# Four decoder layers: the attention output projection and its norm moved from a stage of their own into the end of self-attention and the start of cross-attention

**Trace summary.** One profiled execution on the slowest core, in us unless ns is written; L12 is line 12 of the kernel. 1 busy time (PEld: TensorE's weight loads), 2 busy tenths in 40 slices (PEclk: granted clock), 3 DMA queues, 4 the chain that ended last, 5 costly groups with the idle time before them and its releaser, 6 DMA issues. The chain is left out here.

```text
span 1475.2 us, 27360 instructions
## 1 busy us (share of the span) xinstructions
PE 1325.7 (90%) x10905; PEld 809.0 (55%) x10905; DVE 910.4 (62%) x2248; ACT 713.4 (48%) x1564; POOL 156.9 (11%) x216
## 2 busy tenths in 40 slices
PE   4799898889899889998999789978598999997998
PEld 4444464556545455545544544455246677774776
DVE  4668464754578557866686657774543777774333
ACT  2468222232268555865477547843242666663111
POOL 1213000100003120322022202320000000000000
PEclk9999899999999999999999999999897999998999
DMA  3100000200000000000000000001102000000000
GB/s 116 77 11 3 0 1 1 85 21 0 1 22 3 1 21 22 3 2 20 1 24 2 1 21 23 2 1 46 59 1 117 1 1 1 1 1 0 1 1 15
DMA packets 5454, 27.00 MB, mean 18 GB/s; under 512 B 656, under 2 KB 3024, under 8 KB 4560
## 3 DMA queue, kind: packets, MB, share of 16 engines
q1 hardware_dynamic: 5328, 25.26, 4.7%
HBM read 24.73 MB, written 0.52 MB: 17 GB/s over the span
## 5 line engine op out<-in xcount | busy, mean ns | idle before, releaser
L879 DVE TENSOR_REDUCE minus_max<-ps 128x2 f16<-128x1024 f32 (+2 forms) x320 | 252.6, 826 | 70.8 <-PE ps L869 70.5
L1279 ACT ACTIVATE scratch<-ps 128x512 f32<-128x512 f32 (+1 forms) x480 | 231.4, 536 | 61.5 <-PE ps L1178 55.2
L1452 PEld LDWEIGHTS ps<-weights,hidden 128*128 128x128 f32 x1216 | 144.9, 193 | 28.9 <-issue 24.0
L1253 POOL TENSOR_SCALAR_AFFINE_SELECT scratch<-scratch 128x512 f32<-128x512 f32 x160 | 100.0, 637 | 556.9 <-ACT scratch L1279 556.9
L1452 PE MATMUL ps<-weights,hidden 128*128 128x128 f32 x1216 | 145.4, 276 | 3.9 <-DVE hidden L1519 3.9
L1178 PE MATMUL ps<-stacks 32*128 32x512 f16 (+3 forms) x640 | 141.8, 301 | 0.2
L1192 PE MATMUL ps<-scratch,stacks 128*32 128x256 f32 (+2 forms) x1600 | 125.4, 395 | 0.0
L1519 DVE TENSOR_TENSOR hidden<-hidden,ps 128x512 f32<-128x512 f32 x88 | 60.4, 688 | 98.1 <-ACT hidden L1492 97.7
L1492 ACT ACTIVATE hidden<-ps 128x512 f32<-128x512 f32 x88 | 52.5, 597 | 135.4 <-PE ps L1431 135.4
L863 PE MATMUL ps<-stacks 32*128 32x128 f16 (+3 forms) x640 | 98.5, 304 | 5.0 <-DVE scratch L1024 4.1
L1178 PEld LDWEIGHTS ps<-stacks 32*128 32x128 f16 x640 | 44.9, 92 | 101.0 <-ACT scratch L1279 48.4
(11 more groups left out here) (297 smaller groups left out, 2284.3 us busy)
## 6 DMA issues: line engine op xcount, KB each, us to landing
weights<-in_l3f SPq DMA_DIRECT2D x1, 4184.0 KB, 12.6
weights<-in_l1f SPq DMA_DIRECT2D x1, 3076.0 KB, 10.2
weights<-in_l2b SPq DMA_DIRECT2D x4, 768.5 KB, 4.1
weights<-in_l2a SPq DMA_DIRECT2D x4, 707.5 KB, 4.0
weights<-in_l0f SPq DMA_DIRECT2D x1, 2756.0 KB, 9.2
weights<-in_l3x SPq DMA_DIRECT2D x1, 2126.0 KB, 8.1
weights<-in_l0x SPq DMA_DIRECT2D x1, 2114.0 KB, 10.8
weights<-in_l2f SPq DMA_DIRECT2D x1, 1616.5 KB, 6.9
```

The source lines that it names most:

```text
L879: return core.nc.vector.tensor_reduce(core.minus_max[:, u % 2, i, first:first + HROWS + 1:HROWS], banks[:, :, 0:(i + 1) * P], AX.X, ALU.ma ...
L1253: nc.gpsimd.affine_select(diagonal, diagonal, pattern=[[0, HPC], [1, P]], compare_op=ALU.is_ge, fill=0.0, base=0, channel_multiplier=-1).t ...
L1279: nc.scalar.activation(core.head_probs[:, (u % 2) * HPC + k % HPC, at:at + w], ring_bank(place_of_tile(n))[:, 0:w], ACT.Exp, scale=float(H ...
L1452: last = nc.tensor.matmul(ps[:, 4 + h % 2, i * P:(i + 1) * P], core.hidden[:, h % 2, c, i * P:(i + 1) * P], down[:, e * n_chunks + c, :], ...
```

**Timings so far.**

| | before |
|---|---|
| time, median of 3 | 1476.83 us (1470.63 to 1479.0) |
| profiled execution | 1476.93 us, span 1475.2 us |
| PE busy | 1325.7 us (90%) |
| DVE busy | 910.4 us (62%) |
| ACT busy | 713.4 us (48%) |
| POOL busy | 156.9 us (11%) |
| mean granted TensorE clock | 0.973 |

**Reference program.**

```python
h = rmsnorm(x, n1[l])
q, k, v = split(h @ Wqkv[l].T + bqkv[l])            # q, k turned by RoPE
x = x + causal_attention(q, k, v) @ Wo[l].T + bo[l]
h2 = rmsnorm(x, n2[l])
qc = h2 @ Wq_c[l].T
kc, vc = split(memory @ Wkv_c[l].T)
x = x + softmax(qc @ kc.T * scale + mask) @ vc @ Wo_c[l].T
h3 = rmsnorm(x, n3[l])
x = x + (silu(h3 @ Wg[l].T) * (h3 @ Wu[l].T)) @ Wd[l].T
```

**Patch.** In the four layers the stage `attention_output` is gone. The first batch's transposes, product, addition and norm stand in the last self-attention unit, beside the folding; the second batch's stand in steps 0 to 3 of cross-attention, with the turning and normalising of the last unit ahead of them. The bias row is added by GpSimd in unit 1, the value bias by the activation that takes the transposes out of PSUM. Score tiles 4 and 5, the first two of the second batch, are issued in step 3 after the transposes of tile 2, where they were issued in steps 2 and 3. The cross-attentions of the other blocks are as before.

```diff
@@ cross_attention, TensorE @@
+            if tail is not None:
+                tail.all_out(pe)
             scores(0)
+            if tail is not None:
+                tail.turn_raw(pe)
             scores(1)
-            if before is not None:
+            if tail is not None:
+                tail.attended_in(pe)
+                out.turn(pe, 1)
+            elif before is not None:
                 before.turn(pe, 1)
             for n in range(NT + 2):
-                if n + 2 < NT:
+                late = tail is not None and n in (2, 3)
+                if n + 2 < NT and not late:
                     scores(n + 2)
+                if tail is not None and n == 0:
+                    out.product(pe, 1)
                 if 0 <= n - 2 < NT:
                     output(n - 2)
                 if 0 <= n - 1 < NT:
                     turn(n - 1)
+                if late and n == 3:
+                    scores(NTB)
+                    scores(NTB + 1)
+                if tail is not None and n == 1:
+                    out.bank_free(pe, 1)
+                    before.turn(pe, 1)
                 if n == NT and after is not None:
                     after.turn(pe, 0)
@@ cross_attention, ScalarE @@
         def _(act):
-            if before is not None:
+            if before is not None and tail is None:
                 before.root(act, 1)
                 before.scale_by_scalar(act, 1)
...
+                if tail is not None and n == 0:
+                    out.take(act, 1)
+                if tail is not None and n == 1:
+                    before.root(act, 1)
+                    before.scale_by_scalar(act, 1)
...
+                if tail is not None and n == 1:
+                    before.take(act, 1)
@@ cross_attention, VectorE @@
-            if before is not None:
+            if before is not None and tail is None:
                 before.moments(dve, before.half(1))
                 before.scale_by_vector(dve, 1)
...
+                if tail is not None and n == 2:
+                    before.scale_by_vector(dve, 1)
...
+                if tail is not None and n == 0:
+                    tail.normalise(dve)
+                if tail is not None and n == 1:
+                    out.add(dve, 1)
+                    before.moments(dve, before.half(1))
@@ self_attention, TensorE @@
                         if folded and quarter == 0:
+                            attended_in(pe, NC)
+                            out.turn(pe, 0)
                             fold.project(pe)
+                        if folded and quarter == 1:
+                            out.product(pe, 0)
                         if folded and quarter == 3:
+                            out.bank_free(pe, 0)
                             fold.fold_values(pe)
...
-                    if u >= 1 and quarter == 2:
-                        turn_raw(u - 1)
+                    if u >= 1 and quarter == 2 and (u < UNITS or fold is None):
+                        turn_raw(pe, u - 1)
                     if u >= 1 and quarter < 2:
                         values(u - 1, 2 + 2 * quarter)
                     if u < UNITS and quarter == 3:
                         values(u, 0)
-                    if u == UNITS and quarter == 1:
+                    if u == UNITS and quarter == 0 and after is not None:
+                        pe.wait_ge(*evacuated.at(1))
+                        after.turn(pe, 0)
+                    if u == UNITS and quarter == 1 and fold is None:
                         spin(core, 4, ring_bank(0))
@@ self_attention, GpSimd @@
             for u in range(UNITS):
+                if u == 1 and out is not None:
+                    out.rows(pool)
@@ self_attention, ScalarE @@
+                    if u == UNITS - 1 and out is not None:
+                        if k == 3:
+                            out.take(act, 0)
+                        if k == 8:
+                            after.root(act, 0)
+                        if k == 10:
+                            after.scale_by_scalar(act, 0)
+            if after is not None:
+                after.take(act, 0)
             evacuate_raw(act, UNITS - 1)
@@ self_attention, VectorE @@
-                if u == UNITS - 1 and fold is not None:
-                    fold.spread_heads(dve)
                 for quarter in range(QUARTERS):
                     groups = early(u, quarter)
+                    if u == UNITS - 1 and fold is not None:
+                        if quarter == 0:
+                            fold.spread_heads(dve, (0,))
+                        if quarter == 1:
+                            out.add(dve, 0)
+                            after.moments(dve, after.half(0))
+                        if quarter == 2:
+                            after.moments_in(dve, 0)
+                            fold.spread_heads(dve, (1,))
                     if quarter == 3 and u >= 1:
-                        normalise(u - 1)
+                        normalise(dve, u - 1)
                     if groups:
                         maxima(*groups[0])
                     if len(groups) == 2:
                         maxima(*groups[1])
             if fold is not None:
                 fold.evacuate_keys(dve)
+                after.scale_by_vector(dve, 0)
                 fold.evacuate_values(dve)
-            normalise(UNITS - 1)
-
-        def done(engine):
-            engine.wait_ge(*attended_ready.at(UNITS))
+            else:
+                normalise(dve, UNITS - 1)
+
+        def all_out(engine):
             engine.wait_ge(*exp_ready.at(TILES * UNITS))
-            if fold is not None:
-                engine.wait_ge(*evacuated.at(2))
-    return done
+            engine.wait_ge(*evacuated.at(2))
+
+    return Tail(lambda pe: turn_raw(pe, UNITS - 1), lambda dve: normalise(dve, UNITS - 1), all_out,
+                lambda engine: attended_in(engine, UNITS))
@@ new @@
+class Output:
+
+
+    def __init__(self, name, core, wo, resid, rows, bv, banks):
+        self.core, self.wo, self.resid, self.row, self.bv, self.banks = core, wo, resid, rows, bv, banks
+        self.rows_in, self.turned, self.turned_out, self.output_ready, self.added = core.signals(name, 5)
+
+    def rows(self, pool):
+        self.core.nc.gpsimd.tensor_tensor(self.resid, self.resid, self.row.unsqueeze(1).to_broadcast([P, NT, P]),
+                                          ALU.add).then_inc(*self.rows_in.up(1))
+
+    def turn(self, pe, b):
+        core = self.core
+        for i in range(NTB):
+            last = core.nc.tensor.transpose(core.ps[:, self.banks[b], i * P:(i + 1) * P], core.attended[:, b * NTB + i, :],
+                                            core.consts["ident"])
+        last.then_inc(*self.turned.up(1))
+
+    def take(self, act, b):
+        core = self.core
+        act.wait_ge(*self.turned.at(b + 1))
+        core.nc.scalar.activation(core.attended_t[:, b, :], core.ps[:, self.banks[b], :], ACT.Identity,
+                                  bias=self.bv).then_inc(*self.turned_out.up(1))
+
+    def product(self, pe, b):
+        core = self.core
+        pe.wait_ge(*self.turned_out.at(b + 1))
+        for i in range(NTB):
+            last = core.nc.tensor.matmul(core.ps[:, self.banks[b], i * P:(i + 1) * P], core.attended_t[:, b, i * P:(i + 1) * P],
+                                         self.wo, start=True, stop=True)
+        last.then_inc(*self.output_ready.up(1))
+
+    def add(self, dve, b):
+        core = self.core
+        dve.wait_ge(*self.rows_in.at(1))
+        dve.wait_ge(*self.output_ready.at(b + 1))
+        half = self.resid[:, b * NTB:(b + 1) * NTB, :]
+        core.nc.vector.tensor_tensor(half, half, core.ps[:, self.banks[b], :].rearrange("p (n d) -> p n d", d=P),
+                                     ALU.add).then_inc(*self.added.up(1))
+        dve.wait_ge(*self.added.at(b + 1))
+
+    def bank_free(self, engine, b):
+        engine.wait_ge(*self.added.at(b + 1))
@@ build @@
-                attended = self_attention(core, heads, load_b, ContextFold(core, core.ctx_t, w["wk_cross"], w["wv_cross"],
-                                                                          w["wq_cross"], w["wo_cross"]))
-                second = Norm("norm_a", core, z, "rms", 1e-6, w["n2"], banks=(7, 3))
+                fold = ContextFold(core, core.ctx_t, w["wk_cross"], w["wv_cross"], w["wq_cross"], w["wo_cross"])
+                out = Output("output", core, w["wo_t"], z, w["bo"], w["bv"], banks=(0, 7))
+                second = Norm("norm_a", core, z, "rms", 1e-6, w["n2"], banks=(2, 7))
+                tail = self_attention(core, heads, load_b, fold, out, second)
                 third = Norm("norm_b", core, z, "rms", 1e-6, l2b["n3"], squares=range(NT - 1), scalars=(5, 7), load=load_b)
-                attention_output(core, w["wo_t"], z, w["bo"], w["bv"], before=attended, after=second)
-                cross_attention(core, x_t, z, "mask", before=second, after=third)
```

(34 more changed lines are left out.)

**Forecast.** It took a serial chain at the joint, then VectorE pacing cross-attention, as the bound. Per layer 7.4 - 2.7 - 3.0 = 1.7, say 1.8 us, 7 us in four layers, gave 1469.5 us, range 1460 to 1478.

**Effect.** The edit hardly moved the run time (-0.46%).

The changed kernel takes 1468.84 us (median of 20 runs, 1462.21 to 1472.00) against 1476.03 us for the kernel before, measured beside it (median of 20): a ratio of 0.9954, 95% interval 0.9941 to 0.9966. That is 7.2 us less, 1.8 per decoder layer, against 1469.5 us predicted.

What follows compares the result with a forecast made beforehand.

Steps and rivals of the forecast that it cites:

- Main cause: Joint of self- and cross-attention, four layers: moving work off the serial chain brings the first row maximum about 7.4 us earlier.
- The growth of the last self-attention unit: Last self-attention unit: TensorE still pays four transposes and four products (about 0.6 and 1.0 us), growing it about 1.7 us.
- The joint's gain: Joint before cross-attention: first scores at 658.0 instead of 664.75, first row maximum about 7.4 us earlier per layer.
- The held score tiles: Cross-attention loop: fifth score tile, issued behind the third tile's transposes, comes late; VectorE idles about 3.0 us per layer.
- The second batch's work in the loop: VectorE in cross-attention: addition 0.69, moments 1.2, scaling 0.48, waiting about 0.6, less 0.3 saved; 2.7 us given back.
- quicker first score tile: Start of cross-attention: a somewhat quicker first score tile, counted within the 7.4 us gain, without a size of its own.
- The way to slower: Cross-attention loop: second batch's chain stalls VectorE another 2 to 3 us per layer, 1481 us; slower by over 0.5%: 0.08.

**Why the prediction was right.**

The predicted 1469.5 us (1460 to 1478) met 1468.84 us, and so did the direction. The mechanism was the one forecast. That the number came so close is partly luck: per layer 7.4 us were to be gained at the joint (the stretch from the start of the last self-attention unit to the first row maximum of cross-attention), 2.7 to be given back to the second batch's work in the cross-attention loop and 3.0 to late score tiles. At full clock the three terms measured 6.0, 3.05 and 1.6 us, so that a gain put 1.4 us too high was cancelled by a price put 1.4 too high; the net, 1.4 us per layer, is 0.4 below the 1.8 forecast.

- **Main cause, right.** The serial chain between self-attention and cross-attention is taken apart: the first batch's projection and norm run inside the last self-attention unit, the second batch's inside the first steps of cross-attention. Where the clock did not fall before, the stretch from the last unit's start to the first row maximum shrank from 23.62 to 17.60 us, 6.0 us per layer, and the stretch from there to the last addition grew from 24.57 to 29.22, 4.65. The 1.4 us left per layer, 5.5 in four, are most of the 7.2 us measured. That both halves of the move are needed was shown by moving the first batch alone: 1475.5 us, ratio 0.9992 to the kernel before, 12.4 us more than a kernel that differs from it only in having the second batch's half moved too (1463.1 us).
- **The growth of the last self-attention unit, mis-sized.** 1.7 us were forecast from the durations of four transposes and four products. It grew by 2.27 us: the last self-attention score starts 12.87 us after the unit's start, before 10.60. TensorE's wait of 0.59 us for ScalarE's copy between transposes and product was left out.
- **The joint's gain, mis-sized.** 7.4 us earlier were forecast for the first row maximum of each layer, from one layer's rows. In that layer it did come 7.19 us earlier. But that layer was one of two whose TensorE clock had fallen to 1.2 GHz: its first score tile started 2.54 us ahead of the first maximum, in the third layer 1.38 us. In the layers with the full clock 6.02 us were to be had. The Trainium skill (TensorE: Matmul & The Clock Gate, What's actually happening) says that the activity monitor behind the clock gate runs freely and does not reset when a kernel starts, so that the point at which the clock changes varies. The traces agree in so far as the same code was granted 0.50 and 0.58 of the clock in windows of 4 us at the end of the joint in two of four layers and 1.00 in the other two; the monitor itself no run here shows.
- **The held score tiles, mis-sized.** The changed kernel issues the first two score tiles of the second batch only behind the third token tile's transposes. 3.0 us of idle time were forecast for VectorE, and 3.11 us stand ahead of the fifth row maximum. But 3.0 was counted as a net loss. With the two tiles issued in their usual steps the gap shrank by 2.7 us and the following tiles gave back 1.1: the net price of the hold is 1.6 us per layer, and 1.4 against issuing the first of the two right behind the transposes of the second token tile. That last kernel took 1461.0 us, ratio 0.9899, so that the hold took back about half of what the change could have brought.
- **The second batch's work in the loop, slightly mis-sized the other way.** 2.7 us were forecast. The loop grew by 4.65, of which 1.6 is the hold, so 3.05 remain. 2.6 of them lie ahead of the fourth row maximum, where VectorE also waits 0.84 us for the product (0.6 forecast); the last 0.4 come behind it and were not forecast.
- **Missed: the clock.** The prediction counted a quicker first score tile but no difference between layers. In the profiled executions the falls of the clock made layers 1 and 2 before 2.7 and 1.6 us longer than layers 3 and 4, and none of the changed kernel's layers shows such a length. Whether the other 1.7 us of the medians (7.2 - 5.5) come from there is open: the changed kernel was profiled in one of its two quickest executions (granted clock 0.980, where its usual ones had 0.975 and took about 6 us more), and the interval of the ratio, 5.0 to 8.7 us, also holds 5.5.
- **The way to slower did not come.** It had the second batch's chain stall VectorE by 2 to 3 us more per layer, for 1481 us. In the changed kernel VectorE's longest wait in the loop is the one for the held tile, 3.11 us, and the one for the second batch's product is 0.84.

**What to carry over.**

A serial joint between two pipelined stages can be hidden from both sides, but only the work that the neighbouring engine has room for is gained: here VectorE paced the loop of cross-attention, and 4.65 of the 6.0 us gained ahead of it came back as VectorE's work and waits. Before sizing such a gain from one layer, compare the same stretch in all of them, and take the one with the full clock. Before explaining a difference of medians from two traces, compare each traced execution's time and granted clock with those of its kernel's other executions. Where a tile has to be issued late in TensorE's order, try the first place at which its input is ready: issuing two score tiles one step further on cost 1.4 us per layer here.

**What was not expected of the hardware.**

The same reordering, the first two score tiles of the second batch issued behind the third token tile's transposes, costs 1.6 us per layer in the changed kernel, read where TensorE kept its clock, and 5 us per layer in the kernel before (1496.3 against 1476.7 us). There it cost 2.3 us in the third layer, the one that had the full clock at the held tile, and 2.8 us more in each of the other three; the rest went where the clock fell ahead of it, at the joint of all four layers instead of two. In the second layer TensorE, busy 1.80 of 4 us, was granted 0.50 of the clock in the next 4 us: transposes of 0.60 us took 1.06 and the score product of 1.02 us took 1.92, while the engine had work again. In the third it had been busy 1.56 of 4 us and kept 1.00. The fall is not fixed to a place in the program: with the two score tiles in their usual steps, the changed kernel had it in layers 1 and 3 (29.2 and 29.3 us from the first row maximum to the last addition) and not in layers 2 and 4 (27.6); with the first of them one place later it had it in none of the layers, and all four took 27.8 us. Whether the order keeps the clock up or the phase of the runs did is left open: one execution of each was traced. The issue one place later is 0.2 us per layer slower at full clock; its median was 2.1 us lower (1461.0 against 1463.1, four executions each), but the intervals overlap, so no gain is shown.
